# One mask matmul for the two diagonal blocks of an image, in a vision block whose engine orders, engine choices and PSUM banks are made anew

### What does this kernel compute?

```python
h = tok(x)                                   # patches (196 x 768) @ W.T + b + position
n = layernorm(h)
scores = einsum('bsd,de,bte->bst', n, qk, n) / 16
scores = where(tril(ones(S, S)), scores, -inf)
h = h + einsum('bst,btd,de->bse', softmax(scores), n, ov)
n = layernorm(h)
xr = mu_r * n + (1 - mu_r) * n_prev          # n_prev: the token before, zeros for the first
xk = mu_k * n + (1 - mu_k) * n_prev
out = h + sigmoid(xr @ W_r.T) * (square(relu(xk @ W_k.T)) @ W_v.T)
```

### What does the change do?

The mask tile holds the mask twice. The scores of an image start the bank once, add the products of both query halves, and then add the mask to both diagonal blocks (columns 0 to 97 and 196 to 293) by one matmul of 2 x 98 columns, where there were two of 98. All instruction lists, the engine table and the bank table are replaced. The lists of ScalarE and VectorE are left out below: their calls are the same up to the engine table, in another order.

```diff
 
 BANKS = {
-    "E": {0: (1, 2,), 1: (3, 4,), 2: (5, 2,), 3: (0, 7,)},
+    "E": {0: (3, 7,), 1: (5, 4,), 2: (0, 7,), 3: (2, 3,)},
...
 ENGINES = {
-    "x2_normal": "aaaaaaaaaaaaaaaa", "first_high": "--vaa-av-", "first_low": "--vvv-gv-", "wp_high": "aavvva",
-    "wp_low": "ggvvvv", "pat_high": "-avavaaaa", "pat_low": "-vvgvvggv", "last_gated": "vv", "embed_T": "vavaaava",
-    "ht_done": "vavvaaaa", "q_done": "aaavaava", "p_normal": "vaaavvaavavavvva", "pt_done": "vvvvaaaaaaaavvaa",
-    "z_high": "vavaavav", "prev_r": "aaaavaaa", "prev_k": "aaaavaaa", "relu_done": "aavaaaav", "kk_done": "avaaaaaa",
-    "result_done": "gvgvvvv", "ov_high": "v", "ov_low": "v", "added": "gv", "x_line_copied": "avaa", "w_high": "a-vaa",
-    "w_low": "g-gvv", "h_high": "vavaaava", "h_low": "vvgggvvg", "r_high": "vavvaava", "r_low": "gggvvvgg",
-    "k_high": "vavvaaav", "k_low": "ggvvvgvv", "kk_high": "avaaaaav", "kk_low": "gvgggvvv",
+    "x2_normal": "vvaaaavvaavvaavv", "first_high": "--ava-va-", "first_low": "--vvv-vv-", "wp_high": "aaaavv",
+    "wp_low": "gggvvv", "pat_high": "-aaaaaaaa", "pat_low": "-vvgvvvgv", "last_gated": "vv", "embed_T": "vaavavvv",
+    "ht_done": "aaavaava", "q_done": "vavaaaav", "p_normal": "avvvavvavavvvaaa", "pt_done": "vvaaaaaavvaaaaaa",
+    "z_high": "vavaaaaa", "prev_r": "aaaaaaaa", "prev_k": "aaaaaaaa", "relu_done": "aaaaaava", "kk_done":
+    "vaaaaava", "result_done": "vvvgvgv", "ov_high": "v", "ov_low": "v", "added": "vg", "x_line_copied": "aaaa",
+    "w_high": "v-aav", "w_low": "v-vgv", "h_high": "vvvvvaav", "h_low": "vgvvvggv", "r_high": "aaaaaava", "r_low":
+    "ggvvvggv", "k_high": "aaaavaaa", "k_low": "gggggvgv", "kk_high": "aavaaaaa", "kk_low": "gvgvvgvv",
 }
...
-        ident_bf, mask_bf = sb("ident_bf", [TT, TT], BF16), sb("mask_bf", [TT, TT], BF16)
+        ident_bf, mask_bf = sb("ident_bf", [TT, TT], BF16), sb("mask_bf", [TT, 2, TT], BF16)
...
@@ -547,11 +547,10 @@
 
             for n in range(PC):
                 sp.dma_start(first[:, n, :], head[n]).then_inc(first_came[n], 16)
-            chunk_of_second(6); chunk_of_second(7); patches(1, 1); patches(1, 2); weight(0); weight(1); patches(2, 0)
-            patches(2, 1); weight(2); weight(3); patches(2, 2); weight(4); patches(3, 0); patches(3, 1); patches(3, 2)
-            line_of_x(0); row_of_x(0); line_of_x(1); row_of_x(1); line_of_x(2); row_of_x(2); line_of_x(3); row_of_x(3)
-            store(0, 0); store(0, 1); store(1, 0); store(1, 1); store(2, 0); store(2, 1); store(3, 0); store_last(0)
-            store_last(1)
+            chunk_of_second(6); chunk_of_second(7); patches(1, 1); patches(1, 2); weight(0); patches(2, 0); patches(2, 1)
+            weight(3); weight(4); patches(2, 2); weight(2); patches(3, 1); patches(3, 0); patches(3, 2); line_of_x(0); weight(1)
+            row_of_x(0); line_of_x(1); row_of_x(1); line_of_x(2); row_of_x(2); line_of_x(3); row_of_x(3); store(0, 1); store(0, 0)
+            store(1, 0); store(1, 1); store(2, 0); store(2, 1); store(3, 0); store_last(0); store_last(1)
             for k in range(2):
                 for c in range(DC):
                     if (k, c) != ((PAIRS - 1) % 2, DC - 1):
@@ -587,16 +586,16 @@
             pool.wait_ge(ident_made, 1)
             pool.tensor_copy(ident_bf[:], ident[0:TT, 0:TT]).then_inc(mask_made, 1)
             pool.wait_ge(zeroed, 3)
-            pool.tensor_copy(mask_bf[:], mask[:]).then_inc(mask_made, 1)
+            for h in range(2):
+                pool.tensor_copy(mask_bf[:, h, :], mask[:]).then_inc(mask_made, 1)
             pool.wait_ge(power_made, 1)
-            wp_low_part(pool, 0); wp_low_part(pool, 1); first_low_part(pool, 6); chunk_sum(pool, 0); patches_low(pool, 2, 0)
-            rstd_of_x(0); patches_low(pool, 3, 0); weight_low_part(pool, 0); weight_low_part(pool, 2); patches_low(pool, 3, 1)
-            rstd_of_x(1); hidden_low(pool, 1, 0); hidden_low(pool, 1, 1); rstd_of_x(2); hidden_low(pool, 2, 0); rstd_of_x(3)
-            hidden_low(pool, 3, 1); rstd_of_y(0); rstd_of_y(1); r_low_part(pool, 0, 0); k_low_part(pool, 0, 0)
-            k_low_part(pool, 0, 1); r_low_part(pool, 0, 1); kk_low_part(pool, 0, 0); rstd_of_y(2); rstd_of_y(3)
-            r_low_part(pool, 1, 0); result(pool, 0, 0); kk_low_part(pool, 1, 0); kk_low_part(pool, 1, 1)
-            k_low_part(pool, 2, 1); result(pool, 1, 0); kk_low_part(pool, 2, 0); r_low_part(pool, 3, 0)
-            r_low_part(pool, 3, 1)
+            wp_low_part(pool, 0); wp_low_part(pool, 1); wp_low_part(pool, 2); patches_low(pool, 2, 0); hidden_low(pool, 0, 1)
+            rstd_of_x(0); patches_low(pool, 3, 1); chunk_sum(pool, 1); rstd_of_x(1); hidden_low(pool, 2, 1); rstd_of_x(2)
+            hidden_low(pool, 3, 0); rstd_of_x(3); weight_low_part(pool, 3); rstd_of_y(0); rstd_of_y(1); k_low_part(pool, 0, 0)
+            k_low_part(pool, 0, 1); r_low_part(pool, 0, 0); r_low_part(pool, 0, 1); rstd_of_y(2); k_low_part(pool, 1, 0)
+            k_low_part(pool, 1, 1); kk_low_part(pool, 0, 0); rstd_of_y(3); kk_low_part(pool, 1, 0); k_low_part(pool, 2, 0)
+            r_low_part(pool, 2, 1); k_low_part(pool, 3, 0); kk_low_part(pool, 2, 1); r_low_part(pool, 3, 0); result(pool, 1, 1)
+            result(pool, 2, 1)
...
@@ -948,16 +944,16 @@
 
             def scores(a, i, *free):
                 wait(pe, *free)
-                pe.wait_ge(mask_made, 2)
+                pe.wait_ge(mask_made, 3)
                 wait(pe, *q_done.parts(a, 0, 1))
+                o = bank("S", a, i)[0:TT, 0:2 * T]
                 for h in range(2):
                     qs = slice(i * T + h * TT, i * T + (h + 1) * TT)
                     ks = slice(i * T, i * T + (h + 1) * TT)
                     for c in range(DC):
-                        pe.matmul(bank("S", a, i)[0:TT, query_block(h)], q[a % Q_RING][:, c, qs], hT[a][:, c, ks], start=c == 0,
-                                  stop=False)
-                    mm = pe.matmul(bank("S", a, i)[0:TT, 2 * h * TT:(2 * h + 1) * TT], ident_bf[:], mask_bf[:], start=False, stop=True)
-                mm.then_inc(scored.sem(a), 1)
+                        pe.matmul(bank("S", a, i)[0:TT, query_block(h)], q[a % Q_RING][:, c, qs], hT[a][:, c, ks],
+                                  start=h == 0 and c == 0, stop=False)
+                pe.matmul(by_image(o)[:, :, 0:TT], ident_bf[:], mask_bf[:], start=False, stop=True).then_inc(scored.sem(a), 1)
 
             def turn_p(a, i, *free):
                 wait(pe, *free)
...
@@ -1048,29 +1044,32 @@
             pe.wait_ge(warm_made, 1)
             warm(psum[WARM_BANK], WARM)
             pe.wait_ge(ident_made, 1)
-            embed_first(0, 0); embed_first(0, 1); embed_first(1, 0); embed_first(1, 1); embed_first(2, 0); embed_first(2, 1)
-            embed_first(3, 0); embed_first(3, 1); embed_first(4, 0); embed_first(4, 1); embed_first(5, 0); embed_first(5, 1)
-            embed_chunk(6, 0); embed_chunk(6, 1); turn_h(0, 0); embed_chunk(7, 0); embed_chunk(7, 1); turn_h(0, 1)
-            embed(1, 1, 0); embed(1, 1, 1); mean_columns(0); mean_columns(1); embed(1, 2, 1); embed(1, 2, 0); embed(2, 0, 1)
-            embed(2, 0, 0, ht_done.done(0, 0)); embed(2, 1, 0); embed(2, 2, 0); turn_h(1, 0); turn_h(1, 1); line_of_x(0)
-            embed(2, 1, 1); embed(3, 0, 0); embed(2, 2, 1); embed(3, 0, 1, (centring, 2)); turn_h(2, 0)
-            turn_h(2, 1, (centred[1], DC)); project_q(0, 0); project_q(0, 1); embed(3, 1, 0); embed(3, 1, 1); embed(3, 2, 0)
-            line_of_x(1, ht_done.done(2, 0)); embed(3, 2, 1); project_q(1, 0); project_q(1, 1); turn_h(3, 0); line_of_x(2)
-            turn_h(3, 1); scores(0, 0); scores(0, 1); project_q(2, 0); project_q(2, 1); line_of_x(3)
-            scores(1, 0, x_line_copied.done(CARRIED_X.index(2), 0)); turn_p(0, 0); scores(1, 1); turn_p(0, 1); weigh(0, 0)
-            scores(2, 0); weigh(0, 1); scores(2, 1); turn_p(1, 0); turn_p(1, 1); project_q(3, 0); weigh(1, 0); project_o(0, 0)
-            weigh(1, 1); project_o(0, 1); project_q(3, 1); turn_h2(0, 0); turn_h2(0, 1); scores(3, 0); scores(3, 1)
-            project_o(1, 0); project_o(1, 1); turn_p(2, 0); turn_p(2, 1); turn_p(3, 0); turn_h2(1, 0); weigh(2, 0)
-            turn_p(3, 1); turn_h2(1, 1, pt_done.done(3, 1)); turn_x2(0, 0); weigh(2, 1); turn_x2(0, 1)
-            weigh(3, 0, pt_done.done(3, 3)); weigh(3, 1); project_o(2, 0); project_o(2, 1)
-            turn_x2(1, 0, mixed_k.done(0, 0), mixed_r.done(0, 0)); turn_x2(1, 1); turn_h2(2, 0); turn_h2(2, 1)
-            project_k(0, 0); project_r(0, 0); project_o(3, 0); project_o(3, 1)
-            project_k(0, 1, mixed_k.done(1, 0), mixed_r.done(1, 0)); turn_h2(3, 0, relu_done.done(0, 0)); turn_h2(3, 1)
-            project_r(0, 1, tanhed.done(0, 0)); project_k(1, 0); project_k(1, 1); turn_x2(2, 0); turn_x2(2, 1)
-            project_kv(0, 0); project_kv(0, 1); turn_x2(3, 0); project_r(1, 0); project_r(1, 1); turn_x2(3, 1)
```

(139 more changed lines are left out.)

### Where does the old version spend its time?

How to read it: one execution, slowest core, us unless ns; L and a number is a source line. 1 busy time by engine, 2 the same in 40 slices (tenths; PEclk the granted TensorE clock), 3 DMA queues, 4 the chain that set the end, 5 groups by cost and what they waited for, 6 DMA issues and landing times.

```text
span 116.6 us, 2149 instructions; the slowest of 8 cores (114.3 to 116.6 us)
## 1 busy us (share of the span) xinstructions
PE 108.8 (93%) x670; PEld 102.5 (88%) x670; DVE 93.3 (80%) x271; ACT 67.3 (58%) x161; POOL 44.2 (38%) x50
## 2 busy tenths in 40 slices
PE   6965999999999999999999999999999979999980
PEld 6624979999999999999999999999999868999970
DVE  0127759989988978889854996999989998997961
ACT  5113326163596235886861169899617898997310
POOL 6220303915596945311000030349330776537000
PEclk9999599999999999999999999999999999999999
DMA  2989989991001001011000000000000002201114
GB/s 51 235 229 312 306 276 319 285 335 40 0 1 53 0 26 36 3 51 40 13 6 0 0 3 0 6 0 0 0 0 0 0 0 86 97 34 69 69 69 138
DMA packets 5578, 9.29 MB, mean 80 GB/s; under 512 B 568, under 2 KB 3904, under 8 KB 5568
## 3 DMA queue, kind: packets, MB, share of 16 engines
q1 hardware_dynamic: 5568, 9.17, 25.2%
HBM read 7.55 MB, written 1.61 MB: 79 GB/s over the span
## 4 chain that ended last, share of the span: by engine, by line
PE 76%; DMA 7%; DVE 6%; POOL 4%; issue 3%; SPq 1%; DVEq 0%
PE bank L839 18%; PE bank L841 16%; PE bank L840 16%; PE bank L978 8%; PE bank L957 7%; DMA first<-in_first 7%; PE bank L863 6%; PE bank L967 2%; POOL kkL L283 2%; PE bank L999 1%; DVE statY L679 1%; PE bank L895 1%; POOL gate L503 1%; POOL rstd_shift L572 1%; SPq L549 1%
## 5 line engine op out<-in xcount | busy, mean ns | idle before, releaser
L572 POOL TENSOR_TENSOR rstd_shift<-var_epsY,minus_half 98x4 f32<-98x4 f32 x4 | 4.3, 1073 | 25.8 <-DVE var_epsY L702 25.8
L978 PE MATMUL bank<-PT,ht 98*128 98x196 f32 (+1 forms) x64 | 10.0, 301 | 0.0
L957 PE MATMUL bank<-hT,q 128*98 128x98 f32 (+1 forms) x64 | 9.9, 296 | 0.0
L978 PEld LDWEIGHTS bank<-PT,ht 98*128 98x128 f32 x64 | 9.6, 191 | 0.0
L607 ACT ACTIVATE P<-P,neg_max 98x98 f32<-98x98 f32 (+1 forms) x16 | 6.5, 411 | 4.9 <-DVE neg_max L743 4.8
L839 PE MATMUL bank<-pat1H,WpH 128*128 128x392 f32 x16 | 6.2, 388 | 2.3 <-DVE WpL L283 1.6
L957 PEld LDWEIGHTS bank<-hT,q 128*98 128x98 f32 x64 | 8.1, 166 | 0.2
L462 ACT ACTIVATE x2t<-bank,rstd_shift 98x256 f32<-98x256 f32 x16 | 8.0, 583 | 0.0
L397 ACT ACTIVATE hT<-bank,first 128x392 f32<-128x392 f32 x5 | 2.9, 585 | 8.5 <-PE bank L841 5.1
L567 POOL TENSOR_TENSOR rstd<-var_epsX,minus_half 98x4 f32<-98x4 f32 x4 | 4.0, 1012 | 8.2 <-DVE var_epsX L702 8.2
L283 POOL TENSOR_TENSOR hL<-hT,hH 128x392 fp32r<-128x392 f32 x4 | 5.6, 1397 | 3.8 <-ACT hH L277 3.8
(11 more groups left out here) (177 smaller groups left out, 383.0 us busy)
## 6 DMA issues: line engine op xcount, KB each, us to landing
first<-in_first SPq DMA_DIRECT2D x6, 328.0 KB, 7.0
...
```

What stands on the lines that cost most here:

```text
L572: pool.tensor_tensor(inverse, var_eps["Y"][a][:], minus_half[:], ALU.pow).then_inc(rstd_y.sem(a), 1)
L957: pe.matmul(bank("S", a, i)[0:TT, query_block(h)], q[a % Q_RING][:, c, qs], hT[a][:, c, ks], start=c == 0, stop=False)
L978: mm = pe.matmul(bank("Z", a, m)[:, i * T + k * TT:(i + 1) * T], ht[a % HT_RING][:, 2 * i + k, e], PT[a % 2][:, i, key_block(k)], start=k ...
```

### How long did it take before?

| what | value |
|---|---|
| time, median of 3 runs | 118.01 us (117.0 to 118.83) |
| span of the profiled execution, slowest core | 116.6 us |
| spans of the eight cores | 114.3 to 116.6 us |
| TensorE busy | 108.8 us (93%), 670 matmuls |
| VectorE busy | 93.3 us (80%) |
| ScalarE busy | 67.3 us (58%) |
| GpSimd busy | 44.2 us (38%) |

### What happened to the run time?

Slower: a run takes 6.0% more time than it did.

The change makes the kernel slower: 125.08 us median of four runs (124.08 to 126.48) against 117.97 us (117.0 to 118.83), a ratio of 1.0596 with a 95% interval of 1.047 to 1.0723, about 7 us.

What follows compares the result with a forecast made beforehand. The prediction took TensorE to bound the kernel: 118.0 us, less 0.5 us for fewer mask matmuls and 0.6 us for idle time won back, gives 116.9 us, with a range of 114.9 to 119.3 us.

Steps and rivals of the forecast that it cites:

- TensorE bounds the kernel, and its work hardly shrinks: From 10 us to the tail, TensorE was said to idle only 0.67 us up to 30 us and 0.86 us between 80 and 100 us.
- The mask matmuls, 0.5 us: On TensorE, eight of sixteen mask matmuls go; worth between 0.3 and 1.7 us, taken as a gain of 0.5 us.
- Idle time won back from GpSimd between 80 and 100 us, 0.6 us: TensorE's 0.86 us idle there stood behind GpSimd; the new list puts both GpSimd results at its end, gaining 0.6 us.
- Start and tail unchanged: First chunks' load order and the tail's calls stay, so nothing was counted for the start or the 3.80 us tail.
- The way to the other side: Between 80 and 100 us, feed-forward products wait behind VectorE and GpSimd four times for 1.0 us: 120.9 us; slower by over 2%: 0.12.
- The clock was counted once, for the start: Granted clock of 0.91 in the 20 us after the first 10 us, a loss of about 1.8 us, expected to stay.

### Why was the prediction wrong?

It said 116.9 us, between 114.9 and 119.3 us; the kernel took 125.08 us, against 117.97 us before.

**The main cause.** Over 5 of the 7 us come from one collision: the new list has GpSimd run three split products in a row (3.0 us) just as VectorE starts a product of 98 x 4 numbers, and the tile h2T, which TensorE needs, comes behind that product in VectorE's list. VectorE stood 2.93 us in place of 0.16 us (its instruction was shown as running that long) and TensorE waited 2.5 us on every core. With one wait added to GpSimd's list, so that the small product went first, the ratio to before fell from 1.0596 to 1.0143, that is 5.3 us. On core 1, whose clock was 1.00 and 0.995 in the two, the span fell by 3.5 us; the rest of the 5.3 us reads as clock that came back with the wait gone, so it overlaps with the share of the clock below.

**TensorE bounds the kernel, and its work hardly shrinks.** Right, and it is why the loss is so direct: before, TensorE idled only 1.0 us between 15 and 100 us on core 1, so there was no slack to take up a wait of 2.5 us.

**The mask matmuls, 0.5 us.** Right. With that part of the change alone the kernel took 0.9948 of the time before (0.9904 to 0.9992), a gain of 0.6 us.

**Idle time won back from GpSimd between 80 and 100 us, 0.6 us.** This is the step that failed. It took 0.86 us of idle time of TensorE for waits on GpSimd and counted 0.6 us of them as a gain. TensorE's waits behind 80 us, core 1 of before:

```profile
PE bank L839 <- DVE xrL L283: 0.4, 1, 0.4
PE bank L999 <- ACT x2t L462: 0.3, 1, 0.3
PE bank L839 <- POOL kkL L283: 0.2, 1, 0.2
```

Only the last, 0.15 us, ended with a result of GpSimd; the others ended with one of VectorE and one of ScalarE. (On the profiled core of before the three are 0.33, 0.37 and 0.15 us.) In sum such waits did shrink, from 0.34 + 0.38 + 0.15 = 0.87 us to 0.22 + 0.32 = 0.54 us behind 95 us after, about half of what was forecast. But the step priced GpSimd's list only by when GpSimd's own results are ready. It left out that GpSimd's instructions hold up VectorE while they run. The new tables give GpSimd the two k low parts of pair 1, which VectorE made before, and the new list puts them and a kk low part that GpSimd had before right behind the rstd of pair 2, which VectorE's small product waits for. The new 2.5 us wait is eight times what was won.

**Start and tail unchanged.** Nearly right: idle time in the first 10 us is 2.3 us on the profiled core after and 2.9 us before, and 3.4 us pass behind the last matmul on core 1 before, 3.6 us after.

**The way to the other side.** As the strongest way to a slower kernel it named VectorE in this stretch, with eight more x2 tiles, and products that wait behind it; its 120.9 us was too low. It had the reason wrong. The eight x2 tiles on VectorE are not the loss: back on ScalarE, on top of the added wait, they raised the ratio from 1.0143 to 1.0378. GpSimd's six k low parts in place of three do matter, though not as results that come late: two of them are the first two of the three in a row.

**The clock was counted once, for the start.** The waits brought it back in the middle. On the slowest core the granted clock was 0.50 for 3.4 us behind a wait of 1.3 us and for 6.8 us behind the wait of 2.5 us, that is 1.2 GHz in place of 2.4; core 1, with the same waits and a whole clock, had a span 4.2 us shorter (120.2 and 124.4 us). With 21 matmuls of zeros put on TensorE in the three longest waits the ratio was 1.0440 in place of 1.0596, so the clock is worth about 1.8 us of the loss. The Trainium skill, page "TensorE: Matmul & The Clock Gate", section "What's actually happening", says that TensorE's clock gate passes either the full clock or half of it, and nothing between. The trace of the change agrees: a stretch that holds no switch shows 1.00 or 0.50.

**What is left.** With the one wait added, 1.4% remain. On core 1, whose span is 2.4 us longer than before, the waits of TensorE behind 55 us sum to 2.8 us against 0.9 us before. The largest are 1.0 us for the softmax tile P, a second stand of VectorE beside GpSimd (gone when GpSimd's split product w3L is moved away from it, without a measurable gain in time), and 1.1 us for ZL, the low part of the weighted sums, where the new list has only two calls between the last product that ZL needs and the first that needs ZL. That the latter costs what it shows was read from the trace and not tried.
